# Value projection bank by bank between score tiles, two edge tiles in flight, product split and last low halves moved forward

## What was changed

The value stage is cut into 44 pieces of one PSUM bank (tile by column quarter), each with its own evacuation and its own store of 128 rows of 2 KB, through five one-bank buffers that lie where the sums `acct` come later. Four tiles run ahead of the first score tile; the other seven run behind score tiles 0 to 3 of the first head. The first two edge tiles are loaded ahead of the first spill, and each spill is followed by the store of one edge tile and the load of the tile two further on, so two are in flight. The load of the first head's keys and queries is issued behind the first value tile's stores. The split of the product (`product_high`, `product_low`) moves ahead of the high and low halves and of the normalisation in tiles 2 and 10 of a head. On GpSimd the low parts of the values and the split of the output weights move from tiles 2 to 4 to tiles 4 and 5. At the end, the low halves and the product split come ahead of the row statistics, and the last `attend` is cut in two around the fourth turn back to rows.

```diff
@@ buffers and order of the values
+V_BUFS = 5
+V_FIRST = (0, 1, 2, 3)
+V_BEHIND = ((4, 5), (6, 7), (8,), (9, 10))
+V_PIECES = CG * TILES
...
+    keep.again()
+    v_out = [keep.put(f"v_out{b}", [P, BANK], FP32) for b in range(V_BUFS)]
...
-    v_out = [r.put(f"v_out{b}", [P, C * D], FP32) for b in range(2)]
@@ SyncE
+            for n in range(2):
+                load_edges(n)
             for part in range(PARTS):
...
-                    n = part * 2 * DC + m * DC + dc - 4
-                    if n > 0:
-                        store_edges(n - 1)
+                    n = part * 2 * DC + m * DC + dc - 1
                     if n >= 0:
-                        load_edges(n)
-            n = SPILLS - 4
-            for t in range(TILES):
-                s = t % 2
+                        store_edges(n)
+                        if n + 2 < TILES:
+                            load_edges(n + 2)
+
+            def store_values(t):
                 rows = min(P, N - t * P)
-                sp.wait_ge(set_free[s], V_USE[t] + 1)
-                sp.dma_start(vscr[t * P * C:(t * P + rows) * C, :].rearrange("(p c) d -> p (c d)", c=C),
-                             v_out[s][0:rows, :]).then_inc(v_spilled[s], 16)
-                if t < TILES - n:
-                    store_edges(n + t - 1)
-                    load_edges(n + t)
...
-                if t == 2:
-                    spilled_all(sp)
-                    sp.dma_start(kraw[:, :, :], kscr[:, :, 0:N]).then_inc(k_loaded, 16)
-                    sp.wait_ge(pads_done, 2)
-                    sp.dma_start(qraw[:, :, 0:N], qscr[:, :, 0:N]).then_inc(q_loaded, 16)
+                to = vscr[t * P * C:(t * P + rows) * C, :].rearrange("(p c e) d -> p c (e d)", c=CG, e=C // CG)
+                for c, n in enumerate(v_pieces(t)):
+                    sp.wait_ge(v_free, n + 1)
+                    sp.dma_start(to[:, c, :], v_out[n % V_BUFS][0:rows, :]).then_inc(v_spilled[n % V_BUFS], 16)
+
+            store_values(0)
+            spilled_all(sp)
+            sp.dma_start(kraw[:, :, :], kscr[:, :, 0:N]).then_inc(k_loaded, 16)
+            sp.wait_ge(pads_done, 2)
+            sp.dma_start(qraw[:, :, 0:N], qscr[:, :, 0:N]).then_inc(q_loaded, 16)
+            for t in V_FIRST[1:]:
+                store_values(t)
...
-            for s in range(2):
-                sp.wait_ge(v_spilled[s], 16 * (V_USE[TILES - 2 + (TILES + s) % 2] - PARTS * USES + 1))
+            values_spilled(sp, CG * 2)
             load_values(0)
...
+                if i < len(V_BEHIND):
+                    for n in V_BEHIND[i]:
+                        store_values(n)
@@ GpSimd
+                if t in (4, 5):
+                    split_v(h, t - 4)
+                if t == 5:
+                    split_wo(h)
                 if t % 2 == 0 and t < TILES - 1 and GROUPS * h + t // 2 > 0:
                     shuffle_last(GROUPS * h + t // 2 - 1)
-                if t in (2, 3):
-                    split_v(h, t - 2)
-                if t == 4:
-                    split_wo(h)
@@ ScalarE
+            def evacuate(n):
+                rows, bank = min(P, N - n // CG * P), n if n < 4 else 4 + n % 4
+                act.wait_ge(v_full, n + 1)
+                if n >= V_BUFS:
+                    act.wait_ge(v_spilled[n % V_BUFS], 16 * (n // V_BUFS))
+                nc.scalar.activation(v_out[n % V_BUFS][0:rows, :], ps[0:rows, bank * BANK:(bank + 1) * BANK], ACT.Copy
+                                     ).then_inc(v_free, 1)
+
+            first = [n for t in V_FIRST for n in v_pieces(t)]
+            for n in first[:-4]:
+                evacuate(n)
+            for n in first[-4:]:
+                if n - first[-4] < 3:
+                    split_k(0, n - first[-4])
+                evacuate(n)
...
+                behind = [n for t0 in V_BEHIND[i] for n in v_pieces(t0)] if i < len(V_BEHIND) else []
+                for n in behind[:1]:
+                    evacuate(n)
                 exp(i)
+                for n in behind[1:3]:
+                    evacuate(n)
+                if t in (2, TILES - 1) and begun(i) >= 0:
+                    product_high(begun(i))
                 if t % 2 == 0 and t >= 2 and begun(i + 1) >= 0:
                     high(begun(i + 1), 0)
                 normalise(i)
-                if t % 2 == 0 and t >= 2 and begun(i) >= 0:
+                if t in (4, 6, 8) and begun(i) >= 0:
                     product_high(begun(i))
+                for n in behind[3:]:
+                    evacuate(n)
@@ VectorE
+                if t == TILES - 1 and begun(i) >= 0:
+                    product_low(begun(i))
                 denominator(i)
...
-                if t % 2 == 0 and t >= 2:
-                    if begun(i + 1) >= 0:
-                        low(begun(i + 1), 0)
-                    if begun(i) >= 0:
-                        product_low(begun(i))
+                if t == 2 and begun(i) >= 0:
+                    product_low(begun(i))
+                if t % 2 == 0 and t >= 2 and begun(i + 1) >= 0:
+                    low(begun(i + 1), 0)
+                if t in (4, 6, 8) and begun(i) >= 0:
+                    product_low(begun(i))
@@ VectorE, the end
             add(g - 2)
-            for n in range(3):
+            product_low(g - 1)
+            low(g, 0)
+            add(g - 1)
+            low(g, 1)
+            for n in range(4):
                 statistics(n)
-            product_low(g - 1)
-            add(g - 1)
-            statistics(3)
-            low(g, 0)
-            low(g, 1)
             finish(0, 0, TILES - 3)
@@ TensorE
+            def values(t):
+                rows = min(P, N - t * P)
+                for c, n in enumerate(v_pieces(t)):
+                    bank = n if n < 4 else 4 + n % 4
+                    if n in (0, 4):
+                        pe.wait_ge(set_free[n // 4], PARTS * USES)
+                    if n >= 8:
+                        pe.wait_ge(v_free, n - 3)
+                    for m, (k, (a, b)) in enumerate((k, ab) for k in range(DC) for ab in TERMS):
+                        last = nc.tensor.matmul(ps[0:rows, bank * BANK:(bank + 1) * BANK],
+                                                xt2[a][:, k, t * P:t * P + rows],
+                                                wv2[b][:, k, c * BANK:(c + 1) * BANK], start=m == 0, stop=m == 5)
+                    last.then_inc(v_full, 1)
+
             pe.wait_ge(w_ready, PIECES)
-            for t in range(TILES):
...
+            for t in V_FIRST:
+                values(t)
...
                 scores(i)
+                if i < len(V_BEHIND):
+                    for t in V_BEHIND[i]:
+                        values(t)
...
             project(g - 1)
+            attend(g, 0, HALVES[0][1])
             rows_back(3)
-            attend(g, 0, TILES)
+            attend(g, HALVES[1][0], TILES)
             project(g)
```

More of the change, by code:

```diff
@@ L120, in program @@
     rstd = keep.put("rstd", [P, TILES], FP32)
+    keep.again()
+    v_out = [keep.put(f"v_out{b}", [P, BANK], FP32) for b in range(V_BUFS)]
+    assert keep.next <= keep.start + 4 * DC * N
     r = Region(LANDS * C * D * 4)
@@ L160, in program @@
     vraw = r.put("vraw", [P, TILES, D], FP32)
-    mark = r.next - r.start
     pt_lo_0 = r.put("pt_lo0", [P, TILES, MOST], F32R)
@@ L164, in program @@
     wo_raw = r.put("wo_raw", [P, DC, D], FP32)
-    r.again(mark)
-    v_out = [r.put(f"v_out{b}", [P, C * D], FP32) for b in range(2)]
     r.again()
@@ L198, in program @@
         spilled = [sem(f"spilled{i}") for i in range(BUFS)]
-        v_spilled = [sem(f"v_spilled{i}") for i in range(2)]
+        v_full, v_free = sem("v_full"), sem("v_free")
+        v_spilled = [sem(f"v_spilled{i}") for i in range(V_BUFS)]
         e_loaded = [sem(f"e_loaded{b}") for b in range(EDGES)]
@@ L240, in program, with v_pieces, values_spilled @@
         SPILLS = PARTS * 2 * DC
-        V_USE = [PARTS * USES + t // 2 for t in range(TILES)]
-        SET_ENDS = [PARTS * USES + (TILES + 1) // 2, PARTS * USES + TILES // 2]
+        def v_pieces(t):
+            return range(CG * t, CG * t + CG)
+        def values_spilled(engine, pieces):
+            for b in range(V_BUFS):
+                engine.wait_ge(v_spilled[b], 16 * len(range(b, pieces, V_BUFS)))
         EDGE_ORDER = [(n + EDGES) % TILES for n in range(TILES)]
@@ L308, in _ @@
                                  out_buf[buf][:, 0:step * C]).then_inc(spilled[buf], 16)
-                    n = part * 2 * DC + m * DC + dc - 4
-                    if n > 0:
-                        store_edges(n - 1)
+                    n = part * 2 * DC + m * DC + dc - 1
                     if n >= 0:
-                        load_edges(n)
-            n = SPILLS - 4
-            for t in range(TILES):
-                s = t % 2
+                        store_edges(n)
+                        if n + 2 < TILES:
+                            load_edges(n + 2)
+            def store_values(t):
                 rows = min(P, N - t * P)
```

(61 more changed lines are left out.)

## The computation

```python
q = (x @ Wq).reshape(h, n, d)            # k and v likewise
a = jnp.einsum('hnd,hmd->hnm', q, k) * d ** -0.5
a = a + adj + adj                        # both encodings are adj
mask = adj == 0.0
a = jnp.where(mask, 0.0, softmax(jnp.where(mask, -1000000.0, a)))
out = jnp.einsum('hnm,hmd->hnd', a, v).transpose(1, 0, 2).reshape(n, h * d)
y = layernorm(x + out @ Wout)
```

## Baseline

| what | before |
|---|---|
| median of 3 runs | 1024.63 us |
| profiled execution: its time, its span | 1022.16 us, 1020.4 us |
| busy: TensorE, VectorE, ScalarE, GpSimd | 91%, 59%, 50%, 40% of the span |
| matmuls of `attend` and of the scores (lines 865, 844) | 28% and 26% of the chain that ended last |
| TensorE busy in 170 to 180, 180 to 190, 190 to 200 us | 5.00, 2.50, 8.36 of 10 us |
| granted TensorE clock in the same three stretches | 0.66, 0.77, 0.71 |
| DMA busy share in the six stretches of 10 us from 80 to 140 | 0.93, 0.95, 0.94, 0.90, 0.94, 0.89 |
| last evacuation of the key and query projections begins | 134.82 us |
| issue of the first key load and the first query load | 176.54 and 177.23 us |

### One profiled run, no edit

One profiled execution on the slowest core, in us unless ns is written; L12 is line 12 of the kernel. 1 busy time (PEld: TensorE's weight loads), 2 busy tenths in 40 slices (PEclk: granted clock), 3 DMA queues, 4 the chain that ended last, 5 costly groups with the idle time before them and its releaser, 6 DMA issues.

```text
span 1020.4 us, 14541 instructions
## 1 busy us (share of the span) xinstructions
PE 933.6 (91%) x5588; PEld 849.6 (83%) x5588; DVE 603.9 (59%) x822; ACT 512.5 (50%) x557; POOL 410.7 (40%) x554
## 2 busy tenths in 40 slices
PE   6999997675999999999999999999999999999865
PEld 6999985554898898899889988988998899889855
DVE  5203232124667677767766776777677666767753
ACT  3333331244655646646556556475555565574520
POOL 0000000105843573566447534735673474348210
PEclk9999998798999999999999999999999999999987
DMA  8459987828897789878795977898788969858641
GB/s 301 200 191 327 301 293 240 341 112 229 206 250 202 193 206 244 182 219 225 183 250 136 247 220 187 202 254 175 222 221 188 253 136 251 209 137 187 126 72 54
DMA packets 172153, 213.58 MB, mean 209 GB/s; under 512 B 123762, under 2 KB 144800, under 8 KB 168682
## 3 DMA queue, kind: packets, MB, share of 16 engines
q1 hardware_dynamic: 157236, 184.02, 61.5%
q0 software_dynamic: 14848, 28.64, 15.0%
HBM read 110.70 MB, written 42.29 MB: 150 GB/s over the span
## 4 chain that ended last, share of the span: by engine, by line
PE 68%; DVE 12%; DMA 7%; issue 6%; ACT 3%; SPq 3%; POOL 2%; DVEq 0%; ACTq 0%; POOLq 0%
PE ps L865 28%; PE ps L844 26%; PE ps L878 7%; PE ps L818 5%; DMA edge<-in_adj 5%; SPq L292 2%; PE ps L829 2%; DVE k_lo L661 2%; DVE prob L673 2%; DVE absent L647 2%; DVE edge L650 2%; DMA v_spill<-v_out 2%; DVE pt_lo L703 1%; DVE o_lo L709 1%; DVE turned L695 1%
## 5 line engine op out<-in xcount | busy, mean ns | idle before, releaser
L865 PE MATMUL ps<-pt_hi,v_hi 128*128 128x256 f32 (+3 forms) x880 | 254.8, 290 | 3.8 <-DVE pt_lo L703 3.8
L865 PE MATMUL ps<-pt_hi,v_lo 128*128 128x256 f32 (+3 forms) x880 | 254.5, 289 | 0.0
L865 PE MATMUL ps<-pt_lo,v_hi 128*128 128x256 f32 (+3 forms) x880 | 254.3, 289 | 0.0
L553 ACT ACTIVATE prob<-prob,nmin 128x1354 f32<-128x1354 f32 x88 | 125.8, 1429 | 241.5 <-DVE nmin L673 241.5
L487 POOL DMA_DIRECT2D pt_lo<-turned x320 | 197.1, 624 | 82.7 <-DVE turned L695 54.1
L844 PE MATMUL ps<-k_hi,q_hi 128*128 128x512 f32 x528 | 198.2, 375 | 17.9 <-POOL q_lo L446 9.9
L844 PE MATMUL ps<-k_lo,q_hi 128*128 128x512 f32 x528 | 196.9, 373 | 0.0
L844 PE MATMUL ps<-k_hi,q_lo 128*128 128x512 f32 x528 | 195.6, 370 | 0.0
L865 PEld LDWEIGHTS ps<-pt_hi,v_hi 128*128 128x128 f32 (+1 forms) x880 | 167.3, 190 | 4.0 <-issue 4.0
L865 PEld LDWEIGHTS ps<-pt_lo,v_hi 128*128 128x128 f32 (+1 forms) x880 | 167.2, 190 | 0.0
L865 PEld LDWEIGHTS ps<-pt_hi,v_lo 128*128 128x128 f32 (+1 forms) x880 | 167.0, 190 | 0.0
(11 more groups left out here) (82 smaller groups left out, 1223.7 us busy)
## 6 DMA issues: line engine op xcount, KB each, us to landing
edge<-e_spill SPq DMA_DIRECT2D x85, 677.0 KB, 6.8
pt_lo<-turned SPq DMA_DIRECT2D x192, 88.0 KB, 3.6
pt_lo<-turned POOLq DMA_DIRECT2D x192, 88.0 KB, 4.5
kraw<-k_spill SPq DMA_DIRECT2D x8, 1354.0 KB, 7.4
qraw<-q_spill SPq DMA_DIRECT2D x8, 1354.0 KB, 12.9
v_spill<-v_out SPq DMA_DIRECT2D x10, 1024.0 KB, 4.8
vraw<-v_spill SPq DMA_DIRECT2D x8, 1280.0 KB
e_spill<-edge SPq DMA_DIRECT2D x11, 677.0 KB, 4.1
```

The source lines that it names most:

```text
L553: nc.scalar.activation(prob[b][:, 0:N], prob[b][:, 0:N], ACT.Exp, bias=nmin[:, b:b + 1], scale=-1.0, accum_out=dsum[:, b:b + 1]).then_inc( ...
L865: last = nc.tensor.matmul(o_ps[:, d, 0:c], v2[a][0:rows, k, d * P:(d + 1) * P], p, start=k == 0 and n == 0, stop=k == TILES - 1 and n == 2)
```

## Expected

TensorE, busy for 91% of the span, was taken to bound the kernel. Terms of 29 (value stage), 21 (product split) and 11 us (tail) sum to 61 us: 1024.6 - 61 = 963.6 us, predicted 964, range 954 to 979.

## On the chip

New time over old: 0.9454, so faster.

| what | before | after |
|---|---|---|
| median of 4 runs | 1024.72 us | 968.47 us (967.26 to 970.50) |
| ratio after to before | | 0.9454 (95% interval 0.9430 to 0.9478) |
| profiled execution: its time, its span | 1022.16, 1020.4 us | 969.05, 967.2 us |
| busy: TensorE, VectorE, ScalarE, GpSimd | 91, 59, 50, 40% | 95, 65, 53, 44% |
| TensorE idle, span less busy | 86.8 us | 43.9 us |

The three last rows cut the span at the same work in both kernels. Up to score tile 6 the kernel gained 268.88 - 242.26 = 26.6 us. From there to the last score tile it gained 45.75 - 26.62 = 19.1 us, and in the tail 53.2 - 45.75 = 7.45 us. Of the first 26.6 us, 2.5 were gained before the value stage, ahead of anything that the change touches: in the profiled execution of before the first key matmuls after 12.7 us last 580 ns, in the one after 370 ns. So the value stage itself gave 24.1 us.

A forecast was written before the change was run, and what follows sets the result against it.

The forecast's parts named there:

- The value stage: 29 us forecast: Value stage and first score tiles: 33.2 us of TensorE waits leave 6 us of new ones; with clock, 29 us.
- small packets and exp: Value stage: 2 KB store packets and evacuations behind exp cause new waits, 6 us left for them.
- 2 were forecast: Value stage and first score tiles: a clock that no longer drops gives about 2 us more.
- The product split: 21 us forecast: Every head: o_lo comes before the next score tile ends, removing 14 waits of 22.3 us; 21 us counted.
- The tail: 11 us forecast: Tail: last attention begins near 983, at a better clock than 12.55 us; last product delayed about 1 us; 11 us.
- The way to end slower: 80 to 140 us: edge tiles, spills, small value stores fill DMA engines, costing 70 us; 1034 us, chance of slower 0.03.

## Looking back

### Why the prediction held, and where its terms were off

**The main cause.** The kernel gained 56.25 us, 5.5%, because three kinds of TensorE waits went; of the 53.2 us between the two profiles 42.9 are TensorE idle time. Moving the edge tiles out of the value stage gave 17 us by itself (1005.0 us beside 1022.0, 12 to 22 by the interval; 19.4 us in the trace). Splitting the product earlier in tiles 2 and 10 of each head gave 22 us (with it alone put back the kernel is 2.2% slower, and 14 waits of 22.6 us return). The new order of the tail gave 5 to 7 us. Cutting the value projection into banks and laying it between score tiles, the largest part of the diff, added only 4.7 us, the later splits on GpSimd included, which no run tried alone. The prediction, 964 us within 954 to 979, met 968.47 because its mechanisms were right in the main; each of its three terms was a little or a good deal too large, 29, 21 and 11 us against 24.1, 19.1 and 7.45. These three make 50.65 us. That the time moved by 56.25 owes something to luck: 2.5 us came from the first key matmuls, which ran faster in the profiled execution of the changed kernel for no reason in the change, and the medians lie 3 us further apart than the two profiled executions. The prediction had a term for neither.

**The value stage: 29 us forecast, 24.1 found.** The step said that 33.2 us of waits would leave 6 us of new ones. They left 15.2: 10.4 for evacuations, 2.8 for `pt_lo` and 2.0 for `nmin`. The evacuation waits are again an order in SyncE's queue, one level further on. The stores of the first tiles stand behind 2.7 MB of key and query loads (4.0 us of waiting), those of tile 8 behind eight shuffle transfers, 1.35 MB of keys for the next head and an edge tile (6.5 us). Loading those keys later took the second wait to 1.9 us; giving the stores their own queue took both together to 1.4. The prediction named small packets and exp as the sources of new waits and did not look at what else the queue carries by then. Another 2.3 us, the longer of the waits for `pt_lo`, came when VectorE stood behind GpSimd, as told in the last section. The error was partly made good by the clock, whose mean granted value in this stretch rose from 0.90 to 0.95. TensorE's own time between the last projection evacuation and score tile 6, the stretch less its waits, fell from 134.1 - 33.2 = 100.9 us to 110.0 - 15.2 = 94.8 us for the same matmuls, 6.1 us where 2 were forecast.

**Which part of the diff earned it.** The prediction put the stage's gain down to both parts, the early edge tiles and the interleaving. With the edge tiles alone, the stage's remaining waits on score tiles were 7.5 + 6.0 + 2.0 = 15.5 us; with the interleaving they were replaced by 15.2 us of others. In waits the interleaving earned next to nothing. What it did earn, 4.7 us, is nearly all TensorE's own time: from the last projection evacuation to score tile 6 that was 249.52 - 135.04 - 15.5 = 99.0 us with the edge tiles alone, at a mean granted clock of 0.93, against 94.8 at 0.95 with the whole change.

**The product split: 21 us forecast, 19.1 in the trace, 22 by the run that undid it.** The step said that with the product split ahead `o_lo`, its low half, would come before TensorE asks for it. It does: no such wait is left between 275 and 895 us. The short waits for `pt_lo` that stand there now cost 3.2 us.

**The tail: 11 us forecast, 7.45 found.** Two steps failed. The last attention was to begin 983 - 959.85 = 23.2 us after the last score tile's edges and began after 25.3, because the forecast looked at VectorE's order alone and the last shuffle now sets the begin: eight transfers took 7.9 us to issue, the last landed 4.7 us later, and the two halves of the split took 1.6 and 1.9 us. And the attention was to run at a better clock than its 12.55 us; it took 6.78 + 0.44 + 5.48 = 12.7 us. TensorE had waited 5.6 us for `pt_lo` right before it, and the granted clock from 939 to 953 us was 0.83, hardly above the 0.79 of before.

**The way to end slower did not come up.** Spills and edge tiles do fill the DMA engines. These are stretches of 20 us of the changed kernel, with span, TensorE, its weight loads, VectorE, ScalarE, GpSimd, granted clock, DMA busy share and GB/s:

```profile
40.00:60.00 20.00, 20.00 (x98) 18.16 (x98) 7.34 (x13) 6.73 (x4) 0.00 (x0) 1.00 1.01 384
60.00:80.00 20.00, 20.00 (x98) 18.19 (x97) 8.06 (x11) 6.72 (x4) 1.23 (x1) 1.00 1.02 399
```

and of the kernel before:

```profile
40.00:60.00 20.00, 20.00 (x98) 18.14 (x97) 0.00 (x0) 6.72 (x4) 0.00 (x0) 1.00 0.44 186
60.00:80.00 20.00, 20.00 (x99) 18.18 (x98) 2.96 (x3) 6.73 (x4) 0.00 (x0) 1.00 0.61 219
```

The engines went from 0.44 and 0.61 busy to more than 1.0, and TensorE stayed busy for all of both stretches, with three output buffers for the spills.

### What to carry to other kernels

When an engine waits for an evacuation and the evacuation for a buffer, read on to the queue that empties the buffer, and list everything that stands ahead of the store there; moving that other work into a stretch where the DMA engines were half idle was worth four times what re-cutting the projection was (19.4 us against 4.7 in the traces). When a change lays new transfers into a stretch, list again what the queue will carry at that moment, since a large load for a much later use (here the next head's keys) delays a small store that is wanted now. A value that the next stage asks for first should be made first, even by 2 us: two short waits a head, 14 in all, made this worth about as much as moving the edge tiles.

### What the runs showed of the hardware

**VectorE stopped behind GpSimd.** In the changed kernel the second half of `pt_lo` in the first head took 4.93 us where the same shape took 1.74 us before. VectorE:

```profile
237.40 4.93 DVE L735 TENSOR_TENSOR pt_lo<-pt_lo,pt_hi 128x1536 fp32r<-128x1536 f32 x1
```

GpSimd:

```profile
237.23 3.49 POOL L467 TENSOR_TENSOR v_lo<-vraw,v_hi 128x1536 fp32r<-128x1536 f32 x1
240.67 2.96 POOL L475 TENSOR_TENSOR wo_hi<-wo_raw,zeros 128x256 fp32r<-128x256 f32 x2
```

VectorE's instruction ends at 242.33, 1.6 us after GpSimd's first one does, and GpSimd's next pair then takes 2.96 us where it took 1.44 before. In each of the seven later heads an operation on one element per partition took 3.2 to 3.3 us in the same way, where the same operation took at most 0.8 us from 240 us on before; the last time it ran from 874.53 to 877.80, while GpSimd's split of the values ran from 874.28 to 877.78. The Trainium skill, page "SBUF — State Buffer", section "SBUF: two separate sides", says that the two engines share a port pair as "an exclusive lock, not a bandwidth split", held for the whole instruction, when VectorE reads two inputs in SBUF and GpSimd reads there too; the end times here agree. It cost TensorE 2.3 us once, in the wait for that `pt_lo`; the later stalls stand in no wait of TensorE over 0.3 us. The 4.93 us show in all six profiles of kernels with GpSimd's splits in tiles 4 and 5 and in neither of the two without, where it is 1.74; no run moved these splits alone.

**The first key matmuls run at either of two speeds.** They last 580 ns in the profiled executions of the kernel before, of the one with the edge tiles alone moved, and of the one that loads the next head's keys later, and 370 ns in the other five profiles, though TensorE's program up to there is the same and it stood idle for 0.6 us just before in all of them. It is worth 2.5 us, and what decides it stays open; the granted clock reads 1.00 there in the kernel before and in the changed one alike. The Trainium skill, page "TensorE: Matmul & The Clock Gate", Part 1, calls the number of slow matmuls at a kernel's start "run-variable"; the profiles here agree in that the two kernels that differ by one later load fell on either side.

**One issue from ScalarE can hold it for 3.6 us.** With the value stores issued from ScalarE's queue, most took 0.33 us to issue, the last two 3.57 and 3.24 us, and ScalarE did nothing else meanwhile. Why just these two were long was not tried.
